# A fused alignment and FP4 feed-forward kernel: x quantised two tiles ahead, a rounding constant from ScalarE, the last output in halves, and another hand-over between two recurrences

## The edit

In the quantiser, ScalarE now writes a bfloat16 array with the size of each value (after the fifth step), and two VectorE steps take their rounding constant from it, in place of four that built and used it; the quantiser has eight steps instead of ten. The x of a tile is entered, normalised and quantised two turns ahead in place of one, and the orders of VectorE, ScalarE and GpSimd are changed to suit. The second sample's context has buffers of its own and is split during the first two turns. The transposed h has two buffers, x1 has one for each tile. The last tile's down product goes to two banks of half the columns, and is added and stored in halves; it no longer shares a bank with the tile before. Between the recurrences, the comparison of the last chunk but one moves into the last chunk's rows, the backward scan starts without the last turns and with its first edges set by GpSimd, and the last forward chunk has no weight work.

```diff
             if s and s % 2 == 0:
                 dve.wait_ge(placed, s // 2)
             fill.vector(dve, chunk, 2 * q)
+            if chunk == CHUNKS_ - 1 and q < 2:
+                compare(dve, chunk - 1, 2 * q)
             dve.wait_ge(min_done, s + 1)
             nc.vector.tensor_tensor_scan(R[:, r, 0:1 + CW], u[:, r % (2 * CH), :], Dr[:, r, :],
                                          BIG, ALU.min, ALU.add).then_inc(row_done, 1)
-            if q in CODE_ROWS and chunk:
+            if chunk == CHUNKS_ - 1:
+                if q < 2:
+                    compare(dve, chunk - 1, 2 * q + 1)
+                if q == 2:
+                    compare(dve, chunk - 1, 4)
+            elif q in CODE_ROWS and chunk:
                 compare(dve, chunk - 1, CODE_ROWS.index(q))
             else:
                 if q == CH - 1 and chunk + 1 < CHUNKS_:
                     dve.wait_ge(d_loaded[(chunk + 1) % NCH], ((chunk + 1) // NCH + 1) * 16 * B)
                 fill.vector(dve, chunk, 2 * q + 1)
-        for step in range(5):
-            if CODE_ROWS[step] >= rows_of(CHUNKS_ - 1):
-                compare(dve, CHUNKS_ - 2, step)
         dve.wait_ge(row_done, ROWS)
         for step in range(5):
             compare(dve, CHUNKS_ - 1, step)
...
+        for chunk in (CHUNKS_ - 2, CHUNKS_ - 1):
+            for group in late_groups(chunk):
+                after(group)
         keep_turns(CHUNKS_ - 2)
         keep_turns(CHUNKS_ - 1)
-        act.wait_ge(turns_kept, CHUNKS_)
-        act.sem_inc(codes_ready, 1)
...
+        self.nc.gpsimd.tensor_copy(codes.edges(ROWS - LAG, LAG),
+                                   c["last_edge"][0:PD, :].to_broadcast([PD, LAG])).then_inc(self.cleared, 1)
...
-        dve.wait_ge(codes_ready, CB)
+        dve.sem_inc(row_done, skipped)
+        dve.sem_inc(placed, 1 + skipped // 2)
+        dve.wait_ge(codes_ready, CB - 1)
...
-                if done + LAG < SLOTS:
+                if skipped < done < SLOTS - LAG:
...
-STEPS = 10
+STEPS = 8
...
-ORDERS = {0: "z x0 x1 x2 x3 g0 x4 x5 M g1 x6 x7 x8 x9 m E Z X0 X1 X2 X3 X4 X5 g2 X6 X7 X8 X9".split(),
-          1: "h0 h1 h2 h3 h4 g0 h5 h6 g1 h7 h8 m h9 y g2".split()}
-LAST_ORDER = ("h0 h1 h2 h3 h4 g0 h5 h6 g1 h7 h8 h9".split() +
-              [f"c{k + STEPS * i}" for k in range(4) for i in range(2)] + ["y"] +
-              [f"c{k + STEPS * i}" for k in range(4, STEPS) for i in range(2)] + ["g2"])
-ORDER = "h0 h1 h2 z h3 x0 h4 x1 g0 x2 x3 h5 x4 x5 h6 g1 x6 h7 x7 x8 h8 x9 m h9 y g2".split()
+ORDERS = {0: "e z x0 x1 x2 x3 g0 x4 m x5 x6 x7 g1 E g2 Z X0 X1 X2 X3 X4 X5 X6 X7".split()}
+LAST_ORDER = ("h0 h1 h2 h3 h4 g0 h5 h6 g1 h7".split() + [f"c{k + STEPS * i}" for k in range(5) for i in range(2)] +
+              ["y"] + [f"c{k + STEPS * i}" for k in range(5, STEPS) for i in range(2)] + ["g2"])
+ORDER = "h0 h1 h2 h3 h4 g0 m h5 h6 g1 h7 E Z X0 X1 X2 X3 X4 X5 X6 X7 y g2".split()
...
-    a, p = q["a"][:, 0:w], q["p"][:, 0:w]
+    a, m = q["a"][:, 0:w], q["m"][:, 0:w]
...
     elif k == 5:
-        i = nc.vector.tensor_scalar(p.bitcast(U32), a.bitcast(U32), 0x7F800000, None, ALU.bitwise_and, ALU.bypass)
+        i = nc.vector.scalar_tensor_tensor(a, m, MAGIC, a, ALU.max, ALU.add)
     elif k == 6:
-        i = nc.vector.tensor_scalar(p, p, 1.0, MAGIC, ALU.max, ALU.mult)
-    elif k == 7:
-        i = nc.vector.tensor_tensor(a, a, p, ALU.add)
-    elif k == 8:
-        i = nc.vector.tensor_tensor(a, a, p, ALU.subtract)
+        i = nc.vector.scalar_tensor_tensor(a, m, MAGIC, a, ALU.max, ALU.subtract)
     else:
         i = nc.vector.tensor_tensor(blocks(a), blocks(a), spread(q["scale"]), ALU.mult)
     i.then_inc(done, 1)
...
+def size(nc, q):
+
+
+    return nc.scalar.activation(q["m"], q["a"], ACT.Abs, scale=2.0 ** 22)
...
+    if chunk == CHUNKS_ - 1:
+        return []
...
 
     first, last_, pa, paths = early.first, early.last, early.pa, early.path
...
+        return p_gu[half][0][:, 0:D // 2]
 
     (decoded, chi, box0, box_step, path_ready, aligned, x1_ready, ln_step, rstd_ready, z_ready,
...
         rstd_of(0)
 
         def turn(n, b, t):
-            if inside(n, -2):
-                low(n - 2, qh, hhi, hlo)
-            if inside(n, 1):
-                rstd_of(n + 1)
             if n == 0:
+                rstd_of(1)
                 box(2, 0, 2)
                 low(1, qx, xhi, xlo)
+                box(3, 0, 3)
+                rstd_of(2)
+                split_ctx(0)
+                return
+            if inside(n, 1):
+                low(n + 1, qx, xhi, xlo)
+            if n == 1:
+                split_ctx(1)
             if inside(n, 3):
                 box(n + 3, (n + 3) // NT, (n + 3) % NT)
-            if n and inside(n, 1):
-                low(n + 1, qx, xhi, xlo)
-            if t == 1 and inside(n, NT):
-                split_ctx(b + 1)
+            if inside(n, 2):
+                rstd_of(n + 2)
+            low(n - 1, qh, hhi, hlo)
+            if n == 1:
+                split_ctx(2)
+                split_ctx(3)
         run(turn)
-        low(T - 2, qh, hhi, hlo)
...
         def turn(n, b, t):
-            if inside(n, -2):
-                high(n - 2, qh, h_steps, h_turned, hhi)
+            if n == 0:
+                silu(n, t, 0)
+                size_x(1)
+                silu(n, t, 1)
+                high(1, qx, x_steps, x_turned, xhi)
+                hi_ctx(0)
+                hi_ctx(1)
+                xt_evac(1, 1)
+                silu(n, t, 2)
+                size_x(2)
+                return
+            if inside(n, 1):
+                high(n + 1, qx, x_steps, x_turned, xhi)
+            if n == 1:
+                hi_ctx(2)
+                hi_ctx(3)
             silu(n, t, 0)
+            size_h(n - 1)
             if inside(n, -2):
                 ht_evac(act, n - 2, 0)
             silu(n, t, 1)
             if inside(n, -2):
                 ht_evac(act, n - 2, 1)
+            high(n - 1, qh, h_steps, h_turned, hhi)
+            if inside(n, -2):
                 ht_evac(act, n - 2, 2)
-            if inside(n, 1):
-                high(n + 1, qx, x_steps, x_turned, xhi)
-            if t == 1 and inside(n, NT):
-                hi_ctx(b + 1)
+            if inside(n, 2):
+                size_x(n + 2)
             if inside(n, 1):
                 xt_evac(n + 1, t + 1)
             else:
-                high(n - 1, qh, h_steps, h_turned, hhi)
+                size_chunk(0)
+                size_chunk(1)
             silu(n, t, 2)
...
+            if n < T - 1:
+                nc.vector.scalar_tensor_tensor(y[:, t % 2, :], p_dn[:, :], 1.0 / (HS * WS), x1[:, n, :],
+                                               ALU.mult, ALU.add).then_inc(y_ready, 1)
+                return
+            for half in range(2):
+                at = slice(half * D // 2, (half + 1) * D // 2)
+                dve.wait_ge(dn_ready, T + half)
+                nc.vector.scalar_tensor_tensor(y[:, t % 2, at], dn_last(half), 1.0 / (HS * WS), x1[:, n, at],
+                                               ALU.mult, ALU.add).then_inc(y_ready, 1)
...
+        def down_last(i, half):
+
+
+            f, k = CHUNKS[i]
+            at = slice(half * D // 2, (half + 1) * D // 2)
+            pe.wait_ge(ht_ready, (T - 1) * 3 + i + 1)
+            for kk in range(f, f + k):
+                for a, w in ((0, 0), (0, 1), (1, 0)):
+                    last = nc.tensor.matmul(dn_last(half), hT[:, (T - 1) % 2, a, kk, :], wd[:, w, kk, at],
+                                            start=(kk == 0 and a == 0 and w == 0),
+                                            stop=(kk == FT - 1 and a == 1))
+            if i == 2:
                 last.then_inc(dn_ready, 1)
...
         run(turn)
         for i in range(3):
             turn_h(T - 2, i)
-        down(T - 2)
+        down(T - 2, CHUNKS[:2])
         turn_h(T - 1, 0)
         turn_h(T - 1, 1)
-        down(T - 1, CHUNKS[:2])
+        down(T - 2, CHUNKS[2:])
+        down_last(0, 0)
+        down_last(0, 1)
         turn_h(T - 1, 2)
-        down(T - 1, CHUNKS[2:])
+        for i in (1, 2):
+            for half in range(2):
+                down_last(i, half)
```

More of the change, by code:

```diff
@@ L529, in late_groups, with recurrence @@
     return [g for g in range(CB - 1) if (S + LAG * g + LAG - 1) // CH == chunk]
-def recurrence(nc, es, block, table, rings, edge, al, codes, gr, late, codes_ready, path_room, c, fill, stored):
+def recurrence(nc, es, block, table, rings, edge, al, codes, gr, late, codes_ready, turns_kept, path_room, c, fill, stored):
     def sem(name):
@@ L615, in _ @@
     def _(pool):
-        path_room.clear(pool, gr)
+        path_room.clear(pool, gr, codes, c)
     @block.tensor
@@ L675, in _ @@
                     keep_turns(chunk - 2)
-                if pair == 3 and chunk:
+                if pair == 3 and 0 < chunk < CHUNKS_ - 1:
                     for group in late_groups(chunk - 1):
                         after(group)
-        for group in late_groups(CHUNKS_ - 1):
```

(97 more changed lines are left out.)

61 lines of the change are left out of this document (28 added, 33 removed).

## What the kernel has to compute

```python
def align_one(small, large):                # ctx (512 x 512), layernorm(x) (512 x 512)
    D = pairwise_euclidean(small, large)
    R = dtw_cost(D)                         # R[i,j] = D[i,j] + min(up, left, diag)
    i_idx, j_idx, valid = backtrack(R)      # argmin of diag, up, left from the far corner
    return zeros.at[j_idx].add(small[i_idx] * valid)

x = x + vmap(align_one)(ctx, layernorm(x))
v = layernorm(x)
h = silu(fp4_linear(v, w_gate)) * fp4_linear(v, w_up)     # 512 -> 1408
x = x + fp4_linear(h, w_down)                             # 1408 -> 512
# fp4_linear quantises both operands in blocks of 16: scale = max|.| / 6, round to E2M1, scale back
```

## The kernel as it stood

| stretch of the trace (us) | TensorE busy (us) | VectorE busy (us) | granted TensorE clock, share of full |
|---|---|---|---|
| 600 to 620 | 17.70 | 19.48 | 1.00 |
| 620 to 640 | 16.46 | 19.50 | 0.98 |
| 640 to 660 | 18.83 | 13.62 | 0.85 |
| 700 to 720 | 20.00 | 17.29 | 1.00 |
| 720 to 740 | 20.00 | 16.95 | 1.00 |
| 760 to 780 | 17.48 | 19.46 | 1.00 |
| 780 to 796 | 9.48 | 1.32 | 0.89 |

### Profiler output for the unedited kernel

One profiled execution on the slowest core, in us unless ns is written; L12 is line 12 of the kernel. 1 busy time (PEld: TensorE's weight loads), 2 busy tenths in 40 slices (PEclk: granted clock), 3 DMA queues, 4 the chain that ended last, 5 costly groups with the idle time before them and its releaser, 6 DMA issues. The chain is left out here.

```text
span 795.4 us, 12679 instructions; the slowest of 8 cores (792.6 to 795.4 us)
## 1 busy us (share of the span) xinstructions
PE 545.0 (69%) x2896; PEld 303.0 (38%) x2896; DVE 713.1 (90%) x4157; ACT 346.7 (44%) x1100; POOL 90.8 (11%) x109
## 2 busy tenths in 40 slices
PE   3964666666666666754445556556687979999996
PEld 2423344444344443432223333233243434445452
DVE  5788999999999999989999999999759968887792
ACT  3663444444544456655555455554022222233231
POOL 3330000000000000000000000000055342312220
PEclk9885555555555555555555555555599989999999
DMA  8122112111111111220000010000200000000000
GB/s 250 54 74 47 23 25 36 25 36 24 23 38 23 34 26 24 40 89 14 14 11 27 12 28 23 25 1 1 66 27 1 15 26 27 14 1 14 14 14 26
DMA packets 55464, 25.70 MB, mean 32 GB/s; under 512 B 44644, under 2 KB 45156, under 8 KB 55392
## 3 DMA queue, kind: packets, MB, share of 16 engines
q1 hardware_dynamic: 55392, 24.90, 12.8%
HBM read 19.66 MB, written 5.23 MB: 31 GB/s over the span
## 5 line engine op out<-in xcount | busy, mean ns | idle before, releaser
L639 PE MATMUL edge<-f_R,shift_back 64*64 64x2 f32 x636 | 117.8, 253 | 109.3 <-DVE f_R L599 103.6
L639 PEld LDWEIGHTS edge<-f_R,shift_back 64*64 64x64 f32 x636 | 90.4, 201 | 172.3 <-DVE f_R L599 172.3
L671 ACT ACTIVATE f_u<-edge,big_edge 64x2 f32<-64x2 f32 x318 | 82.3, 259 | 147.3 <-PE edge L639 145.2
L870 DVE TENSOR_TENSOR_SCAN b_N<-codes,b_N 64x33 f16<-64x33 f16 x636 | 134.9, 212 | 3.2 <-ACT codes L933 0.3
L901 PE MATMUL edge<-b_N,shift_on 64*64 64x2 f16 x318 | 66.7, 210 | 96.2 <-DVE b_N L870 91.3
L933 ACT ACTIVATE codes<-edge,last_edge 64x2 f16<-64x2 f32 x318 | 83.7, 263 | 99.2 <-PE edge L901 94.5
L1709 PE MATMUL m_gu<-wgu,m_xT 128*128 128x512 f16 (+1 forms) x576 | 122.4, 370 | 6.0 <-DVE m_h L1589 5.5
L599 DVE TENSOR_TENSOR_SCAN f_R<-f_u,f_Dr 64x17 f32<-64x17 f32 x636 | 110.2, 173 | 1.8
L593 DVE TENSOR_TENSOR f_u<-f_R 64x16 f32<-64x16 f32 x636 | 101.3, 159 | 1.2 <-PEq L167 0.9
L901 PEld LDWEIGHTS edge<-b_N,shift_on 64*64 64x64 f16 x318 | 39.4, 124 | 139.8 <-DVE b_N L870 138.8
L1709 PEld LDWEIGHTS m_gu<-wgu,m_xT 128*128 128x128 f16 x576 | 56.6, 100 | 64.8 <-DVE m_h L1589 7.0
(11 more groups left out here) (180 smaller groups left out, 954.4 us busy)
## 6 DMA issues: line engine op xcount, KB each, us to landing
p_raw<-in_L_ffn_w_gate_dram SPq DMA_DIRECT2D x11, 256.0 KB, 2.9
p_raw<-in_L_ffn_w_up_dram SPq DMA_DIRECT2D x11, 256.0 KB, 2.8
f_Dr<-table SPq DMA_DIRECT2D x160, 16.0 KB, 1.9
d_xin<-in_x_dram SPq DMA_DIRECT2D x4, 512.0 KB, 8.1
table<-d_s SPq DMA_DIRECT2D x8, 256.0 KB, 2.0
m_craw<-in_ctx_dram SPq DMA_DIRECT2D x2, 1024.0 KB, 7.6
m_xin<-in_x_dram SPq DMA_DIRECT2D x8, 256.0 KB, 2.7
p_raw<-in_L_ffn_w_down_dram SPq DMA_DIRECT2D x8, 256.0 KB, 2.6
```

The costliest lines, as they stand in the source:

```text
L639: nc.tensor.matmul(edge[:, (s // 2) % 2, 0:2], c["shift_back"][:, :], R[:, r - 1:r + 1, CW], start=True, stop=True).then_inc(shifted, 1)
L671: nc.scalar.activation(u[:, at:at + 2, 0], edge[:, (s // 2) % 2, 0:2], ACT.Identity, bias=c["big_edge"][0:PD, 0:1]).then_inc(placed, 1)
L870: nc.vector.tensor_tensor_scan(N[:, rho, 0:1 + 2 * CW], codes.halves(SLOTS - 1 - done), N[:, (rho + 1) % BODY, 0:1 + 2 * CW], 1.0, ALU.is_ ...
```

## A guess before measuring

TensorE was taken to bound the last stage, so VectorE savings count only where TensorE waits. Gains of 2.5 (hand-over), 6.7 and 2 (x) and 6 (tail) sum to 17.2 us: 779.8 us predicted, range 773 to 786.

## On the chip

New time over old: 0.9948, so faster.

The changed kernel takes 792.8 us in the median (791.5 to 794.3), 4 us less than the 796.95 us of the kernel before in the same measurement: a ratio of 0.9948, with a 95% interval of 0.993 to 0.9966. The forecast was 779.8 us, with 773 to 786 as the range: the direction was right, but 13 of the 17 us did not come. The profiled execution took 791.52 us; its slowest core, core 6, spans 789.8 us. Times are medians of undisturbed runs, in which neither die is held back at a lower clock; on the chip of the last two experiments the kernel before had no such run, so those two are set against the changed kernel's 792.8 us, without an interval.

What follows compares the result with a forecast made beforehand.

Steps and rivals of the forecast that it cites:

- The step that failed: Start of the last stage: waits around 597 to 619 us stay, VectorE having the same work in another order; no gain.
- the gain of 6.7 us: Last stage, x two tiles ahead: TensorE's 4.7 us wait for x's low part and 2.0 us of clock loss go.
- For x: Last stage: 6.7 us from x two tiles ahead, plus 2 us from waits like the 0.55 us in later turns.
- The hand-over between the recurrences: Last forward to first backward scan: 4.1 us gap shrinks to an estimated 1.6 us of comparison and repair; gain 2.5 us.
- The tail: End of last stage: VectorE finishes earlier, last products get own banks, final sum made in halves; gain 6 us.
- The rival: Six turns: quantisations stop for ScalarE, itself held by an activation awaiting TensorE; 21 us lost, near 801 us; chance slower 0.04.

Runs made afterwards that it cites:

- the last two experiments: Against the changed kernel: x one tile ahead again from tile 3 on, 802.9 us; most of GpSimd's array work of turn 1 left out, 789.0 us.

## Looking back

### Why the prediction was too low

**The main cause: two tiles ahead puts one more x tile into turn 1, in which VectorE had no time to spare.** In a turn of the last stage VectorE quantises one x tile (the stage's input, entered and normalised before that) and one tile of h (the inner activation of the feed-forward part), makes the three gates that form the next h, and the path mask for the alignment. Turn 1 is the second of the eight, counted from 0; before the change VectorE was busy for 19.48 us from 600 to 620 us. Working two tiles ahead means that turn 1 also enters, normalises and quantises x of tile 3, between h of tile 0 and its own last gate. From the first step of that h to the end of the last gate VectorE took 16.4 us before the change (602.63 to 619.02) and 26.4 after it (597.42 to 623.86), though h now has two steps fewer; the extra x accounts for 11.7 us of that (611.68 to 623.39). The rows of the kernel before and, behind them, of the changed one, core 6:

```profile
602.63 1.61 DVE L982 TENSOR_REDUCE m_qh_max<-m_h 128x88 f32<-128x1408 f32 x1
...
611.25 1.98 DVE L998 TENSOR_TENSOR m_qh_a<-m_qh_a,m_qh_p 128x1408 f32<-128x1408 f32 x1
...
613.26 2.46 DVE L1000 TENSOR_TENSOR m_qh_a<-m_qh_a,m_qh_p 128x1408 f32<-128x1408 f32 x1
...
618.48 0.54 DVE L1589 SCALAR_TENSOR_TENSOR m_h<-m_gu,m_act 128x384 f32<-128x384 f32 x1
```

```profile
597.42 1.61 DVE L983 TENSOR_REDUCE m_qh_max<-m_h 128x88 f32<-128x1408 f32 x1
...
611.68 0.67 DVE L1592 TENSOR_TENSOR m_x<-m_xin,al 128x512 f32<-128x512 f32 x1
...
623.31 0.55 DVE L1645 SCALAR_TENSOR_TENSOR m_h<-m_gu,m_act 128x384 f32<-128x384 f32 x1
```

TensorE stood 4.16 us for the path mask and 8.92 us for x of tile 2, and then ran slowly, at a granted clock of 0.72 from 600 to 622.2 us and 0.87 from there to 640. On core 6 the 8 alignment products, 12 and 48 further products took 3.60, 3.25 and 12.88 us where the kernel before took 1.89, 2.12 and 10.72 (twice 5.36) for them: 5.0 us. Up to the move of x of tile 3 out of its bank the changed kernel lost 6.4 us by the medians over the cores. With x of tile 3 taken out of that turn, the 8.92 us fell to 0.75, and 5.3 of the 6.4 us came back. (That kernel as a whole took 802.9 us, because in later turns a move of h on ScalarE stood behind an activation that waited for VectorE.)

**How much of it is the neighbour.** The x steps alone are not that long: they took 8.2 us instead of 11.7 with most of GpSimd's array work of that turn left out. There VectorE needed 20.2 us from the first step of h to the last gate instead of 26.4, the same point came 5.9 us earlier, and the kernel took 789.0 us against 792.8, although it lost 2.3 us to the zeroing of the places left out. GpSimd had also held VectorE up before the change (the two rounding passes over h took 1.98 and 2.46 us then, against 1.62 undisturbed); what is new is that a whole x tile stands beside it. The two shares do not add up: either alone, the x tile out of the turn or GpSimd quiet, gives back most of the 6.4 us (5.3 and 5.9), since TensorE then has work in time. Another order of GpSimd's work was not tried.

The Trainium skill, in SBUF — State Buffer, section "Who interferes with whom", says that the pair of ports that VectorE and GpSimd share is an exclusive lock, and that between a VectorE instruction in a 2-port mode, which tensor_scalar can enter, and one of GpSimd whoever issues first has it for the whole instruction, while the other is blocked fully rather than slowed. The trace agrees for the worst case: the normalising step, a tensor_scalar, began 0.07 us after a GpSimd subtraction of 2.85 us, ended 0.28 us after it, and took 3.06 us instead of 0.57.

**The step that failed.** I wrote that the earlier waits, around 597 to 619 us, stay, because VectorE has the same work there in another order: two quantiser passes less, but another x tile. I never added that up. The four steps that h had after its fifth took 7.2 us in that turn (1.05, 1.73, 1.98 and 2.46), the two that replace them 4.6 (2.29 and 2.35): 2.6 us less. Another x tile was 11.7 more. So the gain of 6.7 us that I took for x two tiles ahead was real where I looked: the wait of 4.71 us at tile 3 is gone and the 36 products behind it take 7.29 us instead of 9.28. But it was a wait moved one turn up and made longer. For x, I forecast 8.7 us of gain; measured are 6.4 lost up to tile 3 and 3.4 gained from tile 3 to tile 7, 3.0 us lost in all. That is 11.7 of the 13 us by which I missed.

**Order explains a part, and was not exhausted.** The wait of 8.92 us ends on a move on ScalarE whose transposes were done 9.8 us earlier, which looks like a plain mistake of order. With ScalarE's two activations swapped, so that this move stood ahead of the sizing of x of tile 3, the kernel took 791.0 us; with the mask first in the turn 791.3; with both and the last gate ahead of the next x 790.3. Each shortened or took away the wait it aimed at, and others of 2 to 4 us (11.91 with the mask alone) stood behind it. These orders give 2.5 us. With all three, two of the waits left, 3.86 and 3.53 us, still ended on moves of ScalarE that stood 4.8 and 4.2 us behind an activation waiting for VectorE. So it is not shown that no order could win back the rest; it is shown that taking work out of that turn wins back most of it.

**The hand-over between the recurrences.** I forecast 2.5 us. The backward recurrence starts 2.2 us sooner, but needs 1.6 us more: its scans take 209.2 us from first to last, where it was 207.7, on every core. So 0.6 us are left. I suspected the weight work that the last forward chunk no longer does; with four places of it put back the backward stretch shortened by 0.3 us and the gap grew by 0.3. The cause of the 1.6 us is open.

**The tail.** I forecast 6 us, a figure that I had not added up from rows, and it gave 6.6. Two readings behind it were off. The wait of 3.48 us did not end on the shared output bank: that was free at 780.62, and the wait ended at 781.64 on ScalarE's move of the turned h, behind a high half for which ScalarE had waited 5.38 us for VectorE. And TensorE was not slow to the end: its granted clock was 0.76 from 781.6 to 788.7 us, but 1.00 from 788.7 to 792.1. What went is the wait of 3.48 us, 1.7 us of clock (24 products took 7.03 us there, and take 5.34 at full clock), a wait of 0.90 us for the last move, and 0.3 us by a last sum of half the columns (0.42 us in place of 0.69): 6.4 of the 6.6 us.

**The rival.** I had named as the way to a slower kernel that every quantisation now stops for ScalarE between its fifth and sixth step, 21 us in six turns. In the steady turns this does not happen: from 700 to 760 us TensorE is busy for 60 of 60 us. But half of its mechanism, ScalarE working in order and held by one activation, is what the 8.92 us in turn 1 ended on: the sizing of x of tile 3 waited for VectorE, and the move of x of tile 2 stood behind it for 7.9 us. I had looked for an activation held by TensorE, as a cost of every turn; this one was held by VectorE, in the first turns.

### What to carry to other kernels

Deeper look-ahead adds one whole unit of work to the fill of the pipeline: before taking a steady-turn gain, add up the pacing engine's steps in the first turns, in the new order, up to each point that another engine waits for. When a swap of two operations removes a wait and others grow behind it, look what each of those ends on: a finished operand stuck behind a waiting activation is still a matter of order, a step of the busy engine itself is not, and then work has to leave that turn. Here GpSimd's array work cost most beside the fill, where VectorE had no slack.

### What the runs showed of the hardware that I had not expected

- A VectorE step beside GpSimd can take several times its own length: 3.06 us against 0.57 for the same 128x512 normalising step. Steps of the h quantiser went from 1.62 to 2.29 and 2.35 us, and GpSimd's own took 2.42 and 2.53 us there, where the same two steps had 1.22 and 1.29 beside other work in the kernel before.
- Even tiny steps are held by writes alone. When GpSimd zeroed two arrays at the start of the stage, three VectorE steps on 2 or 4 columns lasted 2.4 to 2.5 us in place of 0.16, until the second write was over (561.37 us). They started 0.15 us apart and ended together, so the trace does not tell whether each was held or only the first, with the others behind it. The timeline of that kernel, core 0:

```profile
558.77 1.38 POOL L1425 MEMSET m_cparts<- 128x1536 f16 x1 [498.06 <-POOLq L1912]
...
558.84 2.54 DVE L731 TENSOR_SCALAR m_up<-counts 128x4 f32<-128x4 f32 x1
...
560.09 1.28 POOL L1426 MEMSET m_qh_parts<- 128x1408 f16 x1
```
